# Mixture of experts in two blocks: shared expert during the logits, expert products beside the routing

**Profile.** How to read it: one execution, slowest core, us unless ns; L and a number is a source line. 1 busy time by engine, 2 the same in 40 slices (tenths; PEclk the granted TensorE clock), 3 DMA queues, 4 the chain that set the end, 5 groups by cost and what they waited for, 6 DMA issues and landing times. The chain is left out here.

```text
span 1002.8 us, 15645 instructions
## 1 busy us (share of the span) xinstructions
PE 816.6 (81%) x4858; PEld 547.6 (55%) x4858; DVE 625.6 (62%) x1439; ACT 432.9 (43%) x772; POOL 416.6 (42%) x429
## 2 busy tenths in 40 slices
PE   3698889998363299999588999999999999884776
PEld 2355556665252178888445555555555556332665
DVE  4266657776447555555356778778777776623564
ACT  0434444442132032222025666657565757541553
POOL 7233323331250100110102957676675848581343
PEclk9989989999655589999558999999999999986799
DMA  6311111111100100000000000000000000000011
GB/s 218 102 32 37 30 35 42 43 43 43 49 0 3 49 12 2 0 0 0 1 0 2 1 2 1 2 2 1 1 0 1 1 1 2 1 1 25 11 32 42
DMA packets 24657, 21.70 MB, mean 22 GB/s; under 512 B 6339, under 2 KB 19378, under 8 KB 24347
## 3 DMA queue, kind: packets, MB, share of 16 engines
q1 hardware_dynamic: 24218, 20.89, 7.7%
q0 software_dynamic: 384, 0.13, 0.1%
HBM read 10.38 MB, written 2.11 MB: 12 GB/s over the span
## 5 line engine op out<-in xcount | busy, mean ns | idle before, releaser
L1751 DVE TENSOR_REDUCE a_top<-a_ps_m 128x1 f32<-128x512 f32 x256 | 166.8, 665 | 61.7 <-PE a_ps_m L1530 60.9
L1669 ACT ACTIVATE a_expo<-a_ps_s 128x512 f32<-128x512 f32 x256 | 149.6, 603 | 77.1 <-PE a_ps_s L1540 71.4
L1481 POOL TENSOR_TENSOR a_expo_sum<-a_expo_sum,a_expo 128x512 f32<-128x512 f32 x112 | 146.6, 1309 | 17.7 <-ACT a_expo L1669 6.6
L1530 PE MATMUL a_ps_m<-a_key_hi,a_q_hi 128*128 128x512 f32 x256 | 110.2, 436 | 12.2 <-DVE a_top L1751 9.1
L646 DVE TENSOR_TENSOR masked<-ps_e,causal 128x512 f32<-128x512 f32 x128 | 86.1, 684 | 50.9 <-PE ps_e L400 50.5
L1539 PE MATMUL a_ps_s<-a_q_both,a_key_hi 128*128 128x512 f32 x256 | 112.1, 438 | 1.2 <-ACT a_expo L1669 0.6
L1540 PE MATMUL a_ps_s<-a_q_hi,a_key_lo 128*128 128x512 f32 x256 | 102.7, 401 | 0.0
L1481 POOL TENSOR_TENSOR a_expo_sum<-a_expo 128x512 f32<-128x512 f32 x56 | 72.1, 1287 | 69.0 <-ACT a_expo L1669 68.9
L1720 DVE RECIPROCAL a_inverse<-a_total 128x64 f32<-128x64 f32 x128 | 66.3, 531 | 23.8 <-ACT a_total L1658 23.8
L400 PE MATMUL ps_e<-q_heads,k_stack 128*128 128x512 f32 x128 | 61.4, 538 | 23.6 <-DMA q_heads<-q_stack 22.2
L1539 PEld LDWEIGHTS a_ps_s<-a_q_both,a_key_hi 128*128 128x128 f32 x256 | 49.0, 192 | 56.4 <-ACT a_expo L1669 39.9
(11 more groups left out here) (318 smaller groups left out, 1668.5 us busy)
## 6 DMA issues: line engine op xcount, KB each, us to landing
q_heads<-q_stack SPq DMA_DIRECT2D x128, 64.0 KB, 2.0
x<-in_L_attn_x_dram SPq DMA_DIRECT2D x8, 256.0 KB, 2.9
gates<-gate_scratch SPq DMA_DIRECT2D x1, 2048.0 KB, 7.4
out_dram<-x SPq DMA_DIRECT2D x8, 256.0 KB, 2.3
spread_raw<-in_spread_dram SPq DMA_DIRECT2D x1, 1024.0 KB, 7.3
wmod<-in_L_wmod_dram SPq DMA_DIRECT2D x2, 384.0 KB, 3.6
f_wo<-in_L_attn_W_O_dram SPq DMA_DIRECT2D x1, 512.0 KB
z_w<-in_L_ffn_w_dram SPq DMA_DIRECT2D x2, 256.0 KB
```

What stands on the lines that cost most here:

```text
L1481: eng.tensor_tensor(expo_sum[:, h % RING, :], expo[:, h % RING, 0, :] if t == 1 else expo_sum[:, h % RING, :], expo[:, h % RING, t, :], AL ...
L1530: eng.matmul(ps_m[n % 2][:, :], q_hi[:, p, h, t * P:(t + 1) * P], key_hi[:, p, :], start=True, stop=True).then_inc(rough, 1)
L1669: eng.activation(expo[:, h % RING, t, :], ps_s[n % 2][:, :], ACT.Exp, scale=SCALE).then_inc(expo_done, 1)
L1751: eng.tensor_reduce(top[:, n:n + 1], ps_m[n % 2][:, :], AX.X, ALU.max).then_inc(top_done, 1)
```

**Starting point.**

| what | value |
|---|---|
| time, median of 3 runs | 1004.82 us (1002.94 to 1005.88) |
| profiled execution, its time | 1004.75 us |
| profiled execution, its span | 1002.8 us |
| PE / DVE / ACT / POOL busy in the span | 816.6 / 625.6 / 432.9 / 416.6 us |
| mean granted TensorE clock | 0.89 of 2.4 GHz |
| `routing`, `route`, `expert_layers` | 264.5 to 305.3, to 342.5, to 479.4 us |

**Task.**

```python
full_logits = x @ gate_w.T                        # 8 dynamic experts and 1 shared
# per token: top 4 of 8, sparse mixer, capacity by a cumulative sum over all 4096 tokens
global_w = ...                                    # one weight per token and expert
g = einsum('th,eih->tei', x, dyn_gate_w); u = einsum('th,eih->tei', x, dyn_up_w)
y_dyn = einsum('tei,ehi->teh', silu(g) * u, dyn_down_w)
out = einsum('te,teh->th', global_w[:, :8], y_dyn)
y_sh = (silu(x @ sh_gate.T) * (x @ sh_up.T)) @ sh_down.T
out = out + global_w[:, 8:] * y_sh
```

**Patch.** The three blocks are made anew. `routing` becomes `shared_expert`: in it the gate, up, silu, product and down of the shared expert (units 4 and 5) are made for each sequence between the turning and the logits, its result times the residual gate is kept in `y_shared`, and the weights of the dynamic experts are turned in its first three sequences. `route` has the same chain on VectorE without the low parts, and beside it the 32 gate and up products of the dynamic experts, their silu, and silu x up into a large tensor in SBUF, `products`: for the first 24 ScalarE copies up out of PSUM and GpSimd multiplies, for the last 8 (`DIRECT` on) VectorE multiplies from PSUM when its chain is done. `weigh_experts` then only turns and spreads the weights, multiplies `products` by them in place, and makes the down products; ScalarE weighs `y_shared`, GpSimd adds both parts to `x`. The loops over sequences are unrolled in all three. The chain's four tensors of 1024 elements lie in the part of `products` that is written last.

```diff
+def shared_expert(nc, a, k, r):
...
+                for s in range(B):
                     eng.wait_ge(h_done, s + 1)
+                    if s + 1 < B:
+                        norm.tensor_turn(eng, ps_t, s + 1, 1 - s % 2)
+                    eng.wait_ge(h_kept, s + 1)
+                    eng.wait_ge(low_done, s + 1)
+                    gate_up(s, DYN_UNITS)
+                    if s > 0:
+                        down(s - 1, UNITS - 1)
+                    logits(s)
+                    gate_up(s, UNITS - 1)
+                    down(s, DYN_UNITS)
+                    if s < 3:
+                        turn_dyn(s)
+                down(B - 1, UNITS - 1)
...
+                norm.vector_stats(eng, 0, 0)
+                norm.vector_normalise(eng, 0, 0)
+                norm.vector_stats(eng, 1, 1)
+                for i, bank in enumerate((ps_g[0], ps_u[0])):
+                    eng.wait_ge(shared_hi, i + 1)
+                    low_part(i, bank, DYN_UNITS, UNITS, shared_lo)
+                norm.vector_normalise(eng, 1, 1)
+                for s in range(B):
+                    if s + 2 < B:
+                        norm.vector_stats(eng, s + 2, s % 2)
+                    multiply(s, DYN_UNITS)
+                    if s > 0:
+                        keep(s - 1)
+                    if s + 2 < B:
+                        eng.wait_ge(norm.turned, s + 1)
+                        norm.vector_normalise(eng, s + 2, s % 2)
+                    multiply(s, UNITS - 1)
...
+FIRST_EXP, COUNTING, SECOND_EXP = 5, 18, 25
+DIRECT = (B - 2) * DYN_UNITS
...
+            @block.gpsimd
+            def _(eng):
...
+                for n in range(DIRECT):
+                    s, u = divmod(n, DYN_UNITS)
+                    eng.wait_ge(silu_done, n + 1)
+                    eng.wait_ge(up_copied, n + 1)
+                    eng.tensor_tensor(r.product(s, u), silu_g[:, n % 2, :], up_kept[:, n % 2, :], ALU.mult).then_inc(product_done, 1)
...
+                for n in range(B * DYN_UNITS):
+                    s, u = divmod(n, DYN_UNITS)
+                    if n == COUNTING:
...
+                        eng.wait_ge(mask_done, 1)
...
+                    if n >= 2:
+                        eng.wait_ge(silu_done, n - 1)
+                    product3(eng, r, ps_g[n % 2], r.gate_hi[:, u, :], r.gate_lo[:, u, :], s).then_inc(gate_done, 1)
+                    if n >= DIRECT + 2:
+                        eng.wait_ge(direct_done, n - 1 - DIRECT)
+                    elif n >= 2:
+                        eng.wait_ge(up_copied, n - 1)
+                    product3(eng, r, ps_u[n % 2], r.up_hi[:, u, :], r.up_lo[:, u, :], s).then_inc(up_done, 1)
...
+                for n in range(DIRECT, B * DYN_UNITS):
+                    s, u = divmod(n, DYN_UNITS)
+                    eng.wait_ge(silu_done, n + 1)
+                    eng.wait_ge(up_done, n + 1)
+                    eng.tensor_tensor(r.product(s, u), silu_g[:, n % 2, :], ps_u[n % 2][:, :], ALU.mult).then_inc(direct_done, 1)
...
+def weigh_experts(nc, a, k, r, raw):
...
+                turn_weights(0)
+                eng.wait_ge(ready, 1)
+                for u in range(DYN_UNITS):
+                    weigh(0, u)
+                for s in range(B):
+                    if s + 1 < B:
+                        turn_weights(s + 1)
+                    for u in range(DYN_UNITS):
                         down(s, u)
...
+                        if s + 1 < B and u > 0:
+                            weigh(s + 1, u - 1)
+                    if s + 1 < B:
+                        weigh(s + 1, DYN_UNITS - 1)
```

More of the change, by code:

```diff
@@ L795, with product3 @@
 DYN_UNITS = E_DYN * I_DYN // P
-def routing(nc, a, k, r):
+SHARED = range(DYN_UNITS, UNITS)
+SPARE = B - 2
+def product3(eng, r, bank, hi, lo, s):
+    eng.matmul(bank[:, :], hi, r.h_hi[:, s, :], start=True, stop=False)
+    eng.matmul(bank[:, :], hi, r.h_lo[:, s, :], start=False, stop=False)
+    return eng.matmul(bank[:, :], lo, r.h_hi[:, s, :], start=False, stop=True)
+def shared_expert(nc, a, k, r):
     with ExitStack() as stack:
@@ new lines, in down @@
+                def down(s, u):
+                    eng.wait_ge(product_done, s * 2 + u - DYN_UNITS + 1)
+                    if u == DYN_UNITS and s > 0:
+                        eng.wait_ge(y_kept, s)
+                    for t in range(T):
+                        last = eng.matmul(ps_y[:, t * P:(t + 1) * P], product[:, u % 2, t * P:(t + 1) * P], r.down[:, u, :],
+                                          start=(u == DYN_UNITS and t == 0), stop=(u == UNITS - 1), skip_group_check=True)
+                    last.then_inc(down_done, 1)
@@ L1174, in _ @@
-                gate_up(0, 0, first=True)
-                gate_up(0, 1, first=True)
-                turn_weights(0, 0)
-                weigh(0, 0, 0)
-                one_ahead(eng, body)
+                        last = eng.matmul(ps_y[s % 2][:, t * P:(t + 1) * P], r.product(s, u)[:, t * P:(t + 1) * P], r.down[:, u, :],
+                                          start=(u == 0 and t == 0), stop=(u == DYN_UNITS - 1), skip_group_check=True)
+                    if u == DYN_UNITS - 1:
+                        last.then_inc(down_done, 1)
@@ L1196, in _ @@
-                one_ahead(eng, body)
+                    eng.wait_ge(stacked_done, s)
+                    eng.activation(rounded[:, :], ps_t[:, :], ACT.Copy).then_inc(rounded_done, 1)
+                    for t in range(T):
+                        last = eng.activation(r.y_shared[:, s, t, :], r.y_shared[:, s, t, :], ACT.Copy,
+                                              scale=r.weights[:, s * T + t, E_DYN:E_ALL])
+                    last.then_inc(shared_weighed, 1)
             @block.vector
@@ L1242 @@
+                for s in range(B):
+                    stack_parts(s)
+                    if s >= 2:
+                        scale(s - 2)
+                    for u in range(DYN_UNITS):
+                        weigh(s, u)
+                scale(B - 2)
+                scale(B - 1)
 H1, DK, DC = 8, 128, 32
```

600 lines of the change are left out of this document (313 added, 287 removed).

**Forecast.** TensorE was taken to bound `expert_layers`, VectorE's chain `route`, no single engine `routing`. Block changes +27.2 +25.7 −83.4 = −30.5 on a span of 1002.8 give 972.3, with 1.95 around it 974.2 us; range 962 to 988.

**Effect.** Change in run time: -3.7%.

| | time, median of runs | runs |
|---|---|---|
| kernel before | 1005.03 us (1002.94 to 1005.88) | 4 |
| changed kernel | 966.58 us (960.09 to 972.58) | 4 |
| ratio | 0.9633, 95% interval 0.9600 to 0.9665 | |

A forecast was written before the change was run, and what follows sets the result against it.

The forecast's parts named there:

- the forecast's own case: Whole program: the outcome without a rival, 967 to 981 us, chance 0.61.
- What bounds: Before the change: TensorE bounds `expert_layers`, VectorE's chain bounds `route`, `routing` is a four-engine chain; moving work out shortens the program.
- Block A: First block, `shared_expert`: 10.5 before the loop, 49.5 TensorE work, 2.5 end, 5.5 half clock; 68.0 us, 27.2 more.
- contention: New `route`: VectorE steps meeting GpSimd products lose 8 us before `mask`; TensorE's pipe gets 2.4 until counts, 2.0 after.
- The start at half clock costs 5.5: `shared_expert`: clock rises within the first or second sequence, about 11 us of work at half clock, costing 5.5 us.
- Rival 3: `shared_expert` never reaches full clock: 36 us more, program 1010, chance 0.04; the same in `weigh_experts` alone: 1006, chance 0.02.
- Rival 2: Clock rises at once and meetings are rare: first block 4 shorter, second 7, program 963 us; chance 0.12.
- Block B: Second block, new `route`: 32-unit pipe beside VectorE's chain, counts at 32.2, `shifted` at 47.9, end 62.9 us, 25.7 more.
- 0.3 per meeting: New `route`: GpSimd loses 0.3 us each time its product meets a VectorE step, 4.4 us over sixteen meetings.
- Table loads: New `route`, ScalarE: each table load around Exp costs 1.28 us, without the skill's drain of about 1.38 per switch.
- Block C: Third block, `weigh_experts`: TensorE work 42.2, entry 7.2, tail 2.2, half-clock start 1.9; 53.5 us, 83.4 less.
- the 1.0 for a down product: `weigh_experts`: each of 32 down products takes TensorE 1.0 us at full clock, 32 us in all.

The follow-up runs named there:

- tuned: Changed kernel with all 32 second-block products on GpSimd, first Exp before unit 2, counts before 16, second Exp before 28; 959.1 us, ratio 0.9507 to 0.9568 to kernel before.
- count16: Changed kernel with the two token-counting matmuls before unit 16 instead of unit 18 in the second block; 964.6 us, ratio 0.9554 to 0.9626 to kernel before.
- fill: Changed kernel plus eighteen unread matmuls of 512 columns in TensorE's pause before up 26 in the second block; 964.7 us, ratio 0.9530 to 0.9638 to kernel before.
- a_serial: Changed kernel with each first-block down product right behind its own gate and up, so TensorE waits; 1004.1 us, ratio 0.9974 to 1.0030 to kernel before.
- short: Changed kernel with GpSimd's 24 second-block products cut to 64 of 512 columns, the rest zero; 956.4 us, ratio 0.9480 to 0.9552 to kernel before.
- gp32: Changed kernel with the last eight second-block products on GpSimd after a ScalarE copy, not VectorE; 958.2 us, ratio 0.9477 to 0.9583 to kernel before.
- full: tuned plus unread matmuls: 12 before the first block's loop, 12 and 5 at the third block's entry; 953.5 us, ratio 0.9463 to 0.9520 to kernel before.
- best: full with unread matmuls 16, 6 and 4, counts before unit 17, last three products on VectorE; 955.4 us, ratio 0.9484 to 0.9543 to kernel before.

**Why the prediction was right.**

The direction and the mechanism held, and the median was inside the range. But it lies 0.4 us below the forecast's own case, 967 to 981, and the profiled execution, for which the sum was made, lies below the range itself (960.1 against 962). The point was 7.6 us above the median and 14.1 above the profiled execution: 4.6 in A, 3.2 in B, 3.4 in C, 3.0 outside. By its steps:

- **What bounds.** Right: work left C, and B and A took it. TensorE is the bound in C and, behind the start, in A.
- **Block A, 68.0 against 63.4.** The sequence (6.06) was 5.90, 1.3 us over eight. The loop started 11.3 us into the block and not 10.5, since `normalise` 1 runs beside GpSimd's low part and takes 2.05: the contention that I priced in B was left out here. The step that failed is "The start at half clock costs 5.5": 3.9 us ran at half clock and cost 1.8 (273.65 to 278.11 is 4.46 us, for work that takes 2.64 later in the loop). The end was 1.2 shorter. That the clock rose so soon is luck: with the same code 8.3 us (`tuned`) and 9.4 (`count16`, `fill`) ran at half clock, and A was 2.0 and 2.6 longer.
- **Rival 3** named the right danger, and it did not occur: the rows show no wait of TensorE in A's loop. With waits, in `a_serial`, A is 34 us longer, but only some 10 of them are clock, which comes and goes; the 36 by half clock throughout did not appear.
- **Rival 2** (the clock rises at once and meetings are rare: A −4, B −7, 963) came nearer than its 0.12 suggests: A was 4.6 shorter than forecast, largely by the clock, and B 3.2. Meetings were not rare, they cost VectorE less than was charged.
- **Block B, 62.9 against 59.7.** The order of events was right: Exp, counts, `shifted`, up 26. From `shifted` on the terms fit (3.6 us to up 26, then 11.7 against 11.4). The counts came 1.8 earlier and `shifted` 1.6 earlier still. The term that was mis-sized is contention: 8 and 8 us lost by VectorE were forecast, `short` measures 4.6 and 6.7. `mask` therefore was 3.6 us ahead of the counts, not just in time. The counts' own 1.8 is the pipe: GpSimd's late first product and its meetings were charged with 1.0 and 2.4 ahead of them, and in `short`, where GpSimd is out of the way, the counts begin only 1.5 earlier (28.9 us into the block against 30.4).
- **GpSimd's side of it.** I took 0.3 per meeting from a neighbour of 0.69 for all of them. Beside the steps that alone take 1.23, GpSimd's product took 2.17 and 2.27 instead of 1.29: 0.9 to 1.0 lost. Beside the short steps it lost 0.2 to 0.3. So the loss goes with the length of VectorE's step, or with what is left of it. In sum 24 products took 1.457 on average, 4.5 us more than at 1.27, near the 4.4 charged, because few steps are long: a right sum from a wrong price. The row of 1.60 had been misread. VectorE's instruction beside it was under way when GpSimd's began at 584.01:

```profile
583.79 0.69 DVE L1742 TENSOR_TENSOR a_expo_sum<-a_expo 128x512 f32<-128x512 f32 x1
```

It ended at 584.48, so that GpSimd's 0.33 is a wait for its rest of 0.47, and no sign of a price below the whole step. The Trainium skill, "SBUF — State Buffer", section "SBUF: two separate sides", says that whichever starts first has the shared pair for its whole instruction and the other waits; I had set that aside, and the trace agrees with it: GpSimd's two products of 2.17 and 2.27 waited 0.9 and 1.0 for the rest of VectorE's steps of 2.29 and 2.20, and those, 1.23 alone, had waited about 1.0 for GpSimd's.
- **Table loads.** Right: 1.28 each with nothing around them (334.39, 335.69, 336.76 and 338.05 are the starts of load, `Exp`, load and silu). The drain that the Trainium skill, "ScalarE: Activation LUTs", section "What ACT_TABLE_LOAD costs", adds to each switch shows in none of them, as forecast. (Two such drains, 1.38 each, would make 2.8 and not the 2.9 written.)
- **Block C, 53.5 against 50.15.** A sequence of 5.5 was forecast, 4.94 measured, 4.5 us over eight. The step that failed is the 1.0 for a down product, read from one down to the next gate; two downs in a row take 1.71, and a down with its spread 1.13. The entry was 8.3, 1.1 longer than 7.2, as its two turnings and four spreads ran at half clock too.
- **Outside.** "Nothing changes" is true of the code. But the time changes without it: with the same code the stretch behind C took from 515.3 us (`gp32`) to 526.2 (`fill`), and A began between 262.4 and 267.8. So the 3.0 can't be put down to the change.

**What to carry to other kernels.**

Before work is moved beside a chain of another engine, ask which engines then share operands in SBUF, and price both sides by the lengths of the instructions that meet, not by one figure per meeting. Write TensorE's list so that every wait has independent work ahead of it: the same instructions in the plain order gave the whole gain back. Where a wait of a few microseconds can't be removed, matmuls that nobody reads can pay, but their number has to be taken at the clock that they will have.

**What the runs showed of the hardware.**

- A copy of 32 columns from SBUF to SBUF takes 0.18 us alone and 1.15 beside GpSimd's product; a reduction of 1024 elements and the `max_index` scans (0.16) do not change.
- A clock that fell comes back at different moments behind the same instructions: behind up 26 half clock lasted 6.1, 6.1 and 3.1 us in three profiles with the same code in A and B, and in A's loop from 3.9 to 9.4. The time of one program's executions follows (960 to 973 us with a mean clock of 0.919 to 0.903).
- Where a GpSimd product and a VectorE step of two operands in SBUF met, each took longer by about what was left of the other when it began (2.29 and 2.20 for 1.23, 2.17 and 2.27 for 1.29).
- TensorE kept its clock across single waits of 1.05 us (`fill`), of 1.63 (`tuned`) and of 2.30 (`best`, behind the second `Exp`). It lost it 0.7 to 1.2 us behind one of 2.25 (behind the first `Exp` in `short`, `tuned`, `full` and `best`) and 0.3 us behind one of 2.98, and yet kept it in `a_serial` over two sequences with a wait of 2.15 and one of 0.83 each before it fell. So the length of a wait alone does not decide, and what does was not settled. The wait of 2.30 in `best`, and the clock behind it:

```profile
375.68 0.50 PE L802 MATMUL r_ps_dyn_g<-moe_h_hi,moe_gate_hi 128*128 128x512 f32 x1 [2.30 <-ACT r_silu_dyn L1115]
376.00:378.50 2.50, 2.50 (x12) 1.88 (x10) 1.11 (x4) 1.46 (x4) 1.29 (x1) 1.00 0.00 0
```
